# A decoder layer on one core: another order of the beginning, and three matmul chunks of the last layer moved into attention

## The edit

- Beginning: TensorE makes 6 and 5 transposes whose result is not used, before and behind the turn of the first x. The third weight group (its spread, `make`, `high`, `lower`) and the turn of the second x stand in step -2 instead of ahead of all steps and in step -1. Group 5 is prepared in step -1 instead of 0; `add_bias` stands at the end of steps 0 and 1.
- End: three chunks of batch 0 stand in the last attention steps (slots 373, 379, 384), and 13 chunks instead of 16 stand in the slots from 390 up to the last first product; behind it there are 8 as before, one at another slot. Scaling, mixing, adding and the final norm of batches 0 to 2 follow them. A table gives each chunk its bank, and each waits for the chunk that had that bank before.
- The chains of batches 1 and 2 begin 2 and 4 slots later; the preparation of the expert table has eight parts of TensorE work instead of four and other slots; the maximum of the gate-and-up weights is taken earlier.

```diff
--- before.py
+++ after.py
@@ -62,7 +62,7 @@
 
 def prep_step(c):
 
-    return FIRST - 1 if c < 3 else max(c - 5, -1) if c < 8 else c - 6 if c < 32 else c if c < 44 else c + 4
+    return FIRST - 1 if c < 3 else max(c - 6, -1) if c < 6 else c - 5 if c < 8 else c - 6 if c < 32 else c if c < 44 else c + 4
 
 
 def low_step(c):
@@ -87,7 +87,7 @@
 
 PER = 6
 X1_AT = [184, 196, 292, 388]
-CHAIN_AT = [190, 258, 326, 393]
+CHAIN_AT = [190, 260, 330, 393]
 STATS, RSTD, NORM = 0, 1, 4
 X1T, AMAX, SMOOTH, UNSMOOTH, SW, SX = 0, 2, 4, 6, 6, 8
 ROWS, ROWMAX, ROUND_AT, CLIP = 12, 14, 16, 18
@@ -115,21 +115,25 @@
     return [[CHAIN_AT[B - 1] + t for t in ts] for ts in tables]
 
 
-FFN_AT = behind((-3, -2, 1, 2, 4, 6, 13, 14), (18, 20, 21, 24, 27, 31, 34, 35), (38, 39, 41, 55, 56, 57, 64, 71),
+FFN_AT = behind((-20, -14, -9, -3, -2, 1, 2, 4), (6, 13, 14, 18, 20, 24, 27, 31), (38, 39, 41, 55, 56, 64, 71, 72),
                 (GATE[0] + 1,) * FS)
-SCALE_AT = behind((0, 1, 9, 10), (24, 25, 33, 36), (42, 43, 59, 60), (102, 103, 106, 107))
-ADD_AT = behind((3, 13), (27, 38), (50, 62), (105, 109))
-MIX_AT = behind((3, 7, 17, 26), (27, 29, 46, 50), (57, 61, 77, 78))
-TAKE_AT = behind((10, 28), (37, 51), (62, 79))
-STATS3_AT, RSTD3_AT, NORM3_AT = behind((80, 82, 102, 110), (81, 83, 103, 111), (88, 89, 106, 114))
+SCALE_AT = behind((-17, -11, 2, 9), (10, 17, 24, 33), (42, 43, 59, 66), (102, 103, 106, 107))
+ADD_AT = behind((-9, 13), (20, 36), (50, 69), (105, 109))
+MIX_AT = behind((-7, 0, 3, 7), (17, 22, 29, 34), (46, 57, 77, 78))
+TAKE_AT = behind((1, 18), (27, 50), (61, 79))
+STATS3_AT, RSTD3_AT, NORM3_AT = behind((36, 80, 102, 110), (51, 81, 103, 111), (88, 89, 106, 114))
+F_BANKS = [["qk", "v", "score", "ptp", "link", "o", "out0", "score"],
+           ["link", "o", "ptp", "out0", "link", "o", "score", "ptp"],
+           ["link", "o", "out0", "score", "link", "o", "ptp", "out0"],
+           ["score", "ptp", "o", "out0", "out1", "link", "v", "qk"]]
 STORE = 1
 
-IDX_TURN, MIX_TURN, ATOMS_MM, SAME_MM = 15, 20, 24, 34
+IDX_TURN, MIX_TURN, ATOMS_MM, SAME_MM = 15, 20, 24, 44
 ZERO_AT, FFN_IN = 12, 24
 WT_AT = [100, 108]
-SCATTER_AT = 51
-RAW_AT = 144
-WALL_AT = 157
+SCATTER_AT, SCATTER_BY = 63, 5
+RAW_AT = 145
+WALL_AT = 158
 
 
 def program(nc, a, out):
@@ -284,11 +288,9 @@
         def gate_bank(g, j):
             return flat(v_ps) if g == B - 1 and j else x2t_bank(g)
 
-        last_banks = [flat(score), flat(ptp), o_bank[:, :], flat(outs[0]), flat(outs[1]), link_ps[:, :],
-                      flat(v_ps), flat(qk_ps)]
-
+        banks = {"qk": flat(qk_ps), "v": flat(v_ps), "score": flat(score), "ptp": flat(ptp), "o": o_bank[:, :],
+                 "out0": flat(outs[0]), "out1": flat(outs[1]), "link": link_ps[:, :]}
         first_banks = [link_ps[:, :], flat(outs[0]), flat(outs[1])]
-        spare_banks = [flat(ptp), o_bank[:, :], flat(outs[0])]
 
         def of_scaled(g, f):
 
@@ -298,11 +300,12 @@
             return of_scaled(g, f) - HALF
 
         def f_bank(g, f):
-            if g == B - 1:
-                return last_banks[f]
-            if f % CHUNKS < HALF:
-                return flat(score) if f % CHUNKS else link_ps[:, :]
-            return spare_banks[of_mixed(g, f) % 3]
+            return banks[F_BANKS[g][f]]
+
+        def chunk_before(g, f):
+
+            past = [(a, b) for a in range(g + 1) for b in range(FS) if (a, b) < (g, f) and F_BANKS[a][b] == F_BANKS[g][f]]
+            return past[-1] if past else None
 
 
         consts = sem("consts")
@@ -590,7 +593,7 @@
                                                  ident[:, :], ALU.add)
                     ins.then_inc(i_added, 1)
                 for t in range(NS_TILES):
-                    if s == SCATTER_AT + PER * t:
+                    if s == SCATTER_AT + SCATTER_BY * t:
                         scatter(t)
                 for m in range(CHUNKS * KT):
                     if s == WALL_AT + 4 * m + 2:
@@ -625,18 +628,15 @@
                         power(2 + g, [t // 2])
 
             lower(0)
-            lower(2)
             for n in range(FIRST, STEPS + 1):
+                if n == FIRST + 1:
+                    lower(2)
                 for c in range(8, NG):
                     if low_step(c) == n and lowered_by(c) == "pool":
                         lower(c)
                 tail(PER * n)
                 if 0 <= n + 1 < STEPS:
                     normalise(n + 1)
-                if n == -1:
-                    add_bias(0)
-                if n == 0:
-                    add_bias(1)
                 tail(PER * n + 1)
                 tail(PER * n + 2)
                 tail(PER * n + 3)
@@ -644,6 +644,8 @@
                 for c in groups_at(n):
                     if c < 8 and lowered_by(c) == "pool":
                         lower(c)
+                if n in (0, 1):
+                    add_bias(n)
                 if n == 1:
                     pool.dma_start(idx_row[:, :], a["L0_ffn_mask_idx"].rearrange("(a n) -> a n", a=1)
                                    .broadcast_to([P, NS])).then_inc(rows_in, 16)
@@ -791,6 +793,9 @@
                 elif g < B - 1:
 
                     pe.wait_ge(dw_t_made, g + 1)
+                else:
+
+                    pe.wait_ge(f_scaled, HALF)
                 for k in range(KT):
                     for j in range(TB):
                         at = k * S + j * P
@@ -902,15 +907,19 @@
                         pe.wait_ge(gate_read, TB * (g + 1))
                     if g == 0 and f == 0:
 
+                        pe.wait_ge(qk_low, 2 * STEPS)
+                        pe.wait_ge(v_low, UNITS)
+                    if F_BANKS[g][f] == "link" and f == 4 and g == 0:
+
                         pe.wait_ge(dw_t_made, B)
-
-                    if c < HALF and (g or j):
-                        pe.wait_ge(f_scaled, of_scaled(g, f) - HALF + 1)
-                    elif c >= HALF and of_mixed(g, f) >= 3:
-                        pe.wait_ge(f_mixed, of_mixed(g, f) - 3 + 1)
-                    elif c >= HALF and of_mixed(g, f) == 2:
-
+                    if F_BANKS[g][f] == "out0" and g == 0:
                         pe.wait_ge(x1_made, B)
+                    if chunk_before(g, f):
+                        a, b = chunk_before(g, f)
+                        if b % CHUNKS < HALF:
+                            pe.wait_ge(f_scaled, of_scaled(a, b) + 1)
+                        else:
+                            pe.wait_ge(f_mixed, of_mixed(a, b) + 1)
                 elif f == 0:
                     pe.wait_ge(f_scaled, HALF * TB * g)
                     pe.wait_ge(f_mixed, HALF * TB * g)
@@ -940,19 +949,19 @@
                     pe.wait_ge(mix_made, 1)
                     pe.wait_ge(gates_exp, 1)
                     pe.transpose(link_ps[0:ATOMS, 0:EXPERTS], mix, ident[0:EXPERTS, 0:EXPERTS]).then_inc(mix_turned, 1)
-                for quarter in range(4):
-                    if s == ATOMS_MM + quarter:
-                        if quarter == 0:
+                for part8 in range(8):
+                    if s == ATOMS_MM + part8:
+                        if part8 == 0:
                             pe.wait_ge(atoms_in, 16)
                             pe.wait_ge(mix_read, 1)
-                        for t in range(4 * quarter, 4 * quarter + 4):
+                        for t in range(2 * part8, 2 * part8 + 2):
                             last = pe.matmul(link_ps[:, t * EXPERTS:(t + 1) * EXPERTS], atoms_sb[:, t * P:(t + 1) * P],
                                              mix_t, start=True, stop=True)
                         last.then_inc(deltas_made, 1)
-                    if s == SAME_MM + quarter:
-                        if quarter == 0:
+                    if s == SAME_MM + part8:
+                        if part8 == 0:
                             pe.wait_ge(scaled_made, 1)
-                        for t in range(4 * quarter, 4 * quarter + 4):
+                        for t in range(2 * part8, 2 * part8 + 2):
                             last = pe.matmul(link_ps[:, t * EXPERTS:(t + 1) * EXPERTS], same[:, t, :],
                                              scaled[:, t * EXPERTS:(t + 1) * EXPERTS], start=True, stop=True)
                         last.then_inc(sums_made, 1)
@@ -1003,17 +1012,25 @@
                         if s == FFN_AT[g][f]:
                             chunk(g, f)
 
+            def keep_busy(times):
+
+                for _ in range(times):
+                    pe.transpose(flat(v_ps)[:, 0:P], ident[:, :], ident[:, :])
+
             pe.wait_ge(consts, 2)
+            keep_busy(6)
             turn_x(0, flat(score))
+            keep_busy(5)
             pe.wait_ge(blocks_made, 3)
             pe.wait_ge(blocks_in, 16 * STAGES)
-            for c in range(STAGES):
+            for c in range(2):
                 pe.matmul(first_banks[c], blocks, block_rows[:, c, :], start=True, stop=True).then_inc(spread_first, 1)
             pe.wait_ge(b_in, 48)
```

(27 more changed lines are left out.)

## The computation

```python
x = layernorm(x + attention(x))        # 16 heads of 128; weights are 4-bit codes times block scales
x = layernorm(x + xattn(x, guw, dw))   # per batch: two int8-quantised products with silu between
x = layernorm(x + ffn(x))              # 8 experts, top 2, sparse deltas on a shared W

def attention(x):
    q, k, v = (x @ (codes[m] * repeat(scales[m], 32)) + b[m] for m in "qkv")
    p = softmax(q @ k.T / sqrt(128))
    return (p @ v) @ wo + bo

def smooth_quant_linear(x, w):         # used twice in xattn
    s = sqrt(amax(|x|, 0) / amax(|w|, 0))
    xq, wq = round_int8(x / s), round_int8(w * s)
    return xq @ wq.T * x_scale * w_scale.T

def ffn(x):
    rw, top = top2_softmax(x @ gate_w.T)
    # deltas: 2048 values per expert, scattered to places mask_idx of a 256 x 256 matrix
    return x @ W.T + sum_k rw[k] * (x @ delta[top[k]].T)
```

## Where the time went without the edit

| | before |
|---|---|
| time, median of 3 (lowest to highest) | 460.72 us (459.81 to 461.65) |
| the profiled execution: its time, its span | 458.85 us, 457.1 us |
| TensorE busy, whole span | 421.5 us (92%) |
| VectorE, ScalarE, GpSimd busy | 75%, 64%, 55% |
| TensorE busy in 0 to 10 us, 10 to 20 us | 5.10 us, 7.63 us |
| TensorE busy in 390 to 400, 400 to 410 us | 9.17 us, 10.00 us |
| TensorE busy and granted clock in 430 to 440 us | 5.34 us, 0.56 |

### Profiler output for the unedited kernel

One profiled execution on the slowest core, in us unless ns is written; L12 is line 12 of the kernel. 1 busy time (PEld: TensorE's weight loads), 2 busy tenths in 40 slices (PEclk: granted clock), 3 DMA queues, 4 the chain that ended last, 5 costly groups with the idle time before them and its releaser, 6 DMA issues.

```text
span 457.1 us, 9065 instructions
## 1 busy us (share of the span) xinstructions
PE 421.5 (92%) x3127; PEld 394.9 (86%) x3127; DVE 341.2 (75%) x792; ACT 293.2 (64%) x760; POOL 250.7 (55%) x326
## 2 busy tenths in 40 slices
PE   5779999899999999999999999999999987999684
PEld 2768999799999999999989999989899986787473
DVE  1376946988887876778879878799889875675766
ACT  2275534577777679987778778778769764453421
POOL 5184423499988776877445463055575432724333
PEclk9998979999999999999999999999999998999869
DMA  4517899345565666001333341026423000000011
GB/s 137 138 52 230 190 132 239 94 87 111 115 108 118 139 176 210 2 1 47 94 95 114 113 106 27 1 70 102 122 66 93 2 1 0 1 1 0 2 47 46
DMA packets 41171, 39.21 MB, mean 86 GB/s; under 512 B 7165, under 2 KB 39645, under 8 KB 40669
## 3 DMA queue, kind: packets, MB, share of 16 engines
q1 hardware_dynamic: 38120, 36.62, 33.2%
q0 software_dynamic: 2624, 1.72, 2.3%
q10 hardware_dynamic: 380, 0.30, 0.2%
HBM read 35.39 MB, written 3.22 MB: 84 GB/s over the span
## 4 chain that ended last, share of the span: by engine, by line
PE 59%; DVE 15%; ACT 9%; POOL 8%; issue 7%; DMA 1%; ACTq 0%; POOLq 0%; DVEq 0%
PE qk_ps L658 5%; PE qk_ps L660 4%; PE qk_ps L659 4%; PE ptp L717 4%; PE out_ps L658 3%; PE score L658 3%; PE score L659 3%; PE score L660 3%; PE o_ps L658 3%; PE o_ps L660 3%; PE o_ps L659 3%; PE out_ps L660 3%; PE out_ps L659 3%; PE v_ps L658 2%; PE v_ps L659 2%
## 5 line engine op out<-in xcount | busy, mean ns | idle before, releaser
L516 POOL TENSOR_SCALAR prob<-prob,rinv 128x256 f32<-128x256 f32 x128 | 82.2, 678 | 114.5 <-DVE rinv L1315 114.4
L503 POOL TENSOR_TENSOR w_lo<-code,w_hi 128x512 fp32r<-128x512 f32 x55 | 79.8, 1453 | 29.8 <-ACT w_hi L1060 29.5
L658 PE MATMUL qk_ps<-xt_hi,w_hi 128*128 128x256 f32 x256 | 79.4, 310 | 6.7 <-DVE qk_lo L1321 3.0
L1321 DVE SCALAR_TENSOR_TENSOR qk_lo<-qk_ps,bias,qk_hi 128x256 fp32r<-128x256 f32 x128 | 55.8, 477 | 24.7 <-ACT qk_hi L1091 24.2
L660 PE MATMUL qk_ps<-xt_hi,w_lo 128*128 128x256 f32 x256 | 73.5, 287 | 0.0
L659 PE MATMUL qk_ps<-xt_lo,w_hi 128*128 128x256 f32 x256 | 73.4, 287 | 0.0
L1099 ACT ACTIVATE o_hi<-o_ps,bias 128x256 fp32r<-128x256 f32 x64 | 30.5, 477 | 58.2 <-PE o_ps L660 58.0
L1081 ACT ACTIVATE prob<-score,negmax 128x256 f32<-128x256 f32 x128 | 59.9, 478 | 7.6 <-DVE negmax L1333 7.4
L1091 ACT ACTIVATE qk_hi<-qk_ps,bias 128x256 fp32r<-128x256 f32 x128 | 54.0, 477 | 14.9 <-PE qk_ps L660 14.7
L658 PEld LDWEIGHTS qk_ps<-xt_hi,w_hi 128*128 128x128 f32 x256 | 49.8, 194 | 8.3 <-DVE qk_lo L1321 4.0
L1333 DVE TENSOR_REDUCE negmax<-score 128x2 f32<-128x512 f32 x64 | 43.6, 682 | 10.6 <-PE score L660 10.0
(11 more groups left out here) (302 smaller groups left out, 1288.2 us busy)
## 6 DMA issues: line engine op xcount, KB each, us to landing
code<-in_L_attn_wq_codes SPq DMA_DIRECT2D x14, 256.0 KB, 2.6
code<-in_L_attn_wv_codes SPq DMA_DIRECT2D x14, 256.0 KB, 2.6
code<-in_L_attn_wo_codes SPq DMA_DIRECT2D x14, 256.0 KB, 2.8
scal<-in_L_attn_wo_scales SPq DMA_DIRECT2D x56, 64.0 KB, 2.5
scal<-in_L_attn_wq_scales SPq DMA_DIRECT2D x52, 64.0 KB, 3.6
code<-in_L_attn_wk_codes SPq DMA_DIRECT2D x13, 256.0 KB, 2.7
scal<-in_L_attn_wk_scales SPq DMA_DIRECT2D x52, 64.0 KB, 3.7
scal<-in_L_attn_wv_scales SPq DMA_DIRECT2D x52, 64.0 KB, 3.4
```

The lines of the kernel that those rows point to most:

```text
L503: pool.tensor_tensor(weights(c, w_lo_sb), code[c % STAGES][:, :], weights(c, w_hi_sb).bitcast(F32), ALU.subtract).then_inc(w_lo["pool"], 1)
L516: pool.tensor_scalar(prob[n % 2][:, q, :], prob[n % 2][:, q, :], rinv[n % 2][:, q:q + 1], 1.0, ALU.mult, ALU.mult).then_inc(prob_made, 1)
L658: pe.matmul(dst, lh, rh, start=start, stop=False)
L1321: dve.scalar_tensor_tensor(qk_lo[n % 2][:, m, :], qk_ps[:, m, :], bias[:, at:at + 1], qk_hi[n % 2][:, m, :].bitcast(F32), ALU.add, ALU.sub ...
```

## Measured

Slower: a run takes 4.4% more time than it did.

| | before | after |
|---|---|---|
| time, median of 4 (lowest to highest) | 460.26 us (458.60 to 461.65) | 481.27 us (478.94 to 487.44) |
| ratio, 95% interval | | 1.0441 (1.0378 to 1.0505) |
| the profiled execution: time, span | 458.85 us, 457.1 us | 487.44 us, 485.7 us |
| TensorE busy | 421.5 us (92%) | 431.4 us (89%) |

The change makes the kernel 4.4% slower. The profiled execution of the changed kernel, 487.44 us, is a slow run, which the ratio leaves out (the other three took 478.94, 480.30 and 482.25 us), so its differences are some microseconds larger than those of the times.

A forecast was written before the change was run, and what follows sets the result against it. The prediction took TensorE to bound the kernel almost everywhere except at both ends, where it waits on chains through other engines. It summed 460.7 - 3.5 (beginning) - 3.7 (end) = 453.5 us, between 449.5 and 457.5.

The forecast's parts named there:

- the middle only has small pieces moved and I count it as nothing: Between the two ends of the kernel: only small pieces are moved, counted as no gain and no loss.
- The end: Tail and last attention steps: fewer chunks ahead of the last first product and GpSimd's addition moved, 3.7 us gained.
- Three chunks fewer ahead of the last first product: Ahead of that product TensorE is saturated; each chunk costs six matmuls, 1.4 us, so three fewer gain 4.2 us.
- about 1 us for the same chunks in the last attention steps: Last attention steps: the chunks fill TensorE's idle 1.27 and 2.17 us for o_lo; what does not fit costs this.
- 0.5 us for GpSimd's addition: The 1.30 us addition of chunks leaves the way of the last batch's balance; mostly overlapped, so 0.5 us gained.
- Behind the first product the chain is latency and moves along unchanged: After the last first product: the remaining chain keeps its length, so time gained ahead of the product stays gained.
- the sentence on the other side: Slower case, about 463 us, chance 0.06: last steps stretched 4 us, later weights 3 us, later batch-2 chain 3 us.
- The beginning: Start of the kernel: TensorE's waits on chains through other engines shrink, 3.5 us gained.
- 1.4 us: Beginning: TensorE's wait for the second batch's xt_lo goes away, its work falling into the first qk_lo wait.
- most of 1.8 us: Beginning: most of TensorE's wait for w_lo goes, as group 5's no longer stands behind a GpSimd bias addition.
- half a microsecond back: Beginning: group 2's weights are made later and can hold the first v projection about this long, a cost.
- The two forecast waits: Beginning: TensorE's waits for the second batch's xt_lo, 1.4 us, and w_lo, 1.8 us, were to go or mostly go.

## Afterwards

### Why the prediction was wrong

The prediction was 453.5 us, 7 us faster; the measured time is 481.27 us, 21 us slower than before (460.26 us). Two parts of the change are enough for it. The scatters every 5 slots, alone in the kernel before, give the ratio 1.0236 (1.0162 to 1.0309); the new end alone gives 1.0194 (1.0153 to 1.0234); their product is 1.0435, and the whole change gives 1.0441 (1.0378 to 1.0505).

**The step that failed first: "the middle only has small pieces moved and I count it as nothing".** The main cause of the slowdown is there. Sixteen indirect scatters of the expert table were issued by GpSimd once per attention step (6 slots) and now come every 5 slots. GpSimd works in order, and each scatter waits in its queue until the one before has landed (median 4.1 us from issue before and 3.9 us in the changed kernel). With one scatter per step a lowering and a normalisation always lie between two of them, and over all 16 GpSimd waits 2.4 us for landings. With 5 slots the scatters wander through the step; where only one of these two lies between two scatters, GpSimd stands still for up to 2.8 us; in the profiled execution of the changed kernel (487.44 us) the waits come to 13.1 us. Behind them stands the normalisation of the probabilities, for which TensorE waits 9.9 us there instead of 2.1. With nothing but the spacing changed in the kernel before, GpSimd waited 8.8 us for landings and TensorE 6.3 us for the normalisation. The waits are not the whole loss: in that kernel the steps in question took 9.1 us longer, of which TensorE idled 5.1 us and was 4.0 us longer at the same 574 matmuls. Its granted clock was 0.96 over these steps instead of 1.00, which makes about 3 us of the 4.0 (an estimate: 0.04 of 77.4 us), and it was low right behind the two longest of these waits (0.57 in 107 to 111 us, behind 1.84 us, and 0.63 in 161 to 165 us, behind 2.21 us). Changing only the 6 to a 5 in the kernel before made it 10 us slower (468.44 against 458.23 us); going back to one scatter per step in the changed kernel took the ratio from 1.0441 to 1.0310, 6 us, with about 5 us of that edit's own costs still in it. The spacing also puts the same 16 scatters into fewer steps; no run separates that from their wandering, but of the six waits in the trace of the changed kernel, 1.6 to 2.8 us each, five stand where only a lowering or only a normalisation lies between two scatters. A sign of the danger stood in the profile before: GpSimd was busy 76 of 90 us in this stretch (90 to 180 us), while its 55% over the span looks harmless.

In the trace of the changed kernel a scatter is a bar of 1.59 us on GpSimd, and it lands 3.9 us after issue (medians). The Trainium skill, page "Perfetto Trace Analysis", section "DMA Instruction — SWDGE (GPSIMD)", says that the profiler ends such an instruction when its descriptors are generated and not when the data has moved. The trace agrees: the bar covers 1.59 of the 3.9 us to the landing for which the next scatter waits.

**The end: predicted a gain of 3.7 us, measured a loss of 9 us.** Its pieces:
- Three chunks fewer ahead of the last first product, predicted at 4.2 us, less about 1 us for the same chunks in the last attention steps, and 0.5 us for GpSimd's addition: 3.7 us net. With the new end but the chains at their old slots, the product came 3.2 us earlier after the last turn of probabilities, and step 61 to that turn took 8.1 us instead of 7.5, so 2.6 us net. The mechanism was right, the size too large. The terms can't be told apart more finely, because two of the three moved chunks run behind the last turn: one chunk fewer lies between turn and product, TensorE's waits for o_lo there fell from 2.4 to 0.8 us, and the granted clock, 0.57 in 383 to 387 us of the kernel before, right behind its wait of 2.17 us, stayed at 1.00.
- "Behind the first product the chain is latency and moves along unchanged" is the step that failed. What follows the product is VectorE's dequantisation, and VectorE works in order as well. Before, it needed 3.0 us from the start of batch 2's routing and then idled 3.71 us until the product came. That was room for a product 3.2 us earlier, but the change filled it: a mixing (1.00 us) and the statistics of batch 0 (1.0 us; their slot was moved 44 slots forward, right ahead of the dequantisation) now stand there too, and with longer pieces of the routing VectorE is busy for 5.9 us without a gap. The dequantisation came 38.3 us after the last turn against 38.5, so the 3.2 us were lost.
- The later chains of batches 1 and 2 had no term in the sum, only a place in the sentence on the other side (3 us). They are the main cause of the loss at the end: with them back at their old slots the new end was 0.4% slower than before instead of 1.9%. Half of it lies in attention: steps 10 to 61 took 276.7 us with the later chains and 273.3 us without, and for one q_t of ScalarE TensorE waits 1.28 us, where it had waited 0.22 us. That the cause is a shift that isn't a multiple of 6, which puts the pieces elsewhere in the step, is an argument; a shift by whole steps wasn't run. The other half, 3.7 us, lies between the last turn and the dequantisation, and most of it ahead of the product: that came 37.2 us after the turn instead of 34.6, with a wait of TensorE of 1.8 us for ScalarE's x and a granted clock of 0.51 right behind it.

```profile
395.05 1.10 PE L803 MATMUL v_ps<-ident,x 128*128 128x128 f32 x4 [1.81 <-ACT x L1168]
```

```profile
395.00:398.50 3.50, 3.45 (x10) 2.89 (x11) 0.85 (x2) 1.30 (x3) 1.09 (x3) 0.51 0.01 2
```

The remaining 1.1 of the 3.7 us are routing and statistics on VectorE between product and dequantisation (4.8 us instead of 3.75). With the later chains alone in the kernel before, only the loss in attention appeared (4 us).

**The beginning: predicted a gain of 3.5 us, measured none** (467.28 us with the new beginning, 467.29 us without, the new end and the scatters of the kernel before in both; each from four executions, so to within about 2.5 us). The terms that were named, 1.4 us, most of 1.8 us and half a microsecond back, come to 2.7 us at most; for the rest of the 3.5 no size was given. The two forecast waits did disappear, and the pair of traces shows step 2 starting 2 us earlier (38.09 against 40.11 us). What took it back is seen only in part. The weights of group 5 are now asked for in step -1, before their scales have landed; VectorE waits for them, and qk_lo behind it comes late. These are VectorE and TensorE of the changed kernel:

```profile
26.66 1.29 DVE L1313 TENSOR_TENSOR code<-code,scal 128x512 f32<-128x512 f32 x1 [1.23 <-DMA scal<-in_L_attn_wk_scales]
```

```profile
28.80 0.39 PE L660 MATMUL qk_ps<-xt_hi,w_hi 128*128 128x256 f32 x1 [1.92 <-DVE qk_lo L1338]
```

By step 10 the lead of 2 us in that pair is 0.9 us. TensorE idled less in between with the new beginning, 3.7 us instead of 4.9, but its matmuls took 2.4 us longer, at a granted clock of 0.89 instead of 0.91. Each trace is one execution, and the time from step 2 to step 10 lies between 55.1 and 60.9 us over the eight traces, whatever the kernel, so how the rest went isn't settled; the measured sum, nothing, is.

**What stays open.** The products at slot 44 with the longest wait of the changed trace beside them (8.05 us in step 6) looked like a second cause, and no run tested them alone. With them back at slot 34 and all of the table's preparation as before, the kernel was 4 us (by the medians) to 5.8 us (by the ratios) faster than with only one scatter per step, and 5.3 us of costs that belong to that other edit stand against that; so nothing is left for them, to within about 2 us. The extra transposes at the start weren't tested alone either; the matmuls fall from 0.41 to 0.28 us at 19.7 us in the changed kernel, before at 21.6 us, and the total of the beginning includes it.

### What to carry to other kernels

In a software pipeline whose engines work in order, give a background task the period of the pipeline and choose its place in the step: another period puts it in turn at every place of the step, also right ahead of the piece that the bottleneck waits for. Here 5 slots instead of 6 cost 10 us, and chains moved by 2 and 4 slots cost 4 us. A wait inside a queue (here for a landing scatter) is invisible as long as enough other work lies in front of it, so before pieces are moved, look at the busy share of that engine in that stretch and not over the span. And when a queue ahead of a chain is shortened, look up how long the next engine had been idle when the result came (3.71 us here) and what the change puts into that idle time: work moved there eats the gain. Count a wait of the bottleneck with the lower clock that can follow it.

### What was not expected of the hardware

The same transfers at the same place differed much from one execution to the next: the zeroing of the table took 18.7 to 24.2 us to land over eight traces, and VectorE's wait for the output weights' scales beside it ran from 1.8 to 11.0 us. No run shows why. Losses read from single traces in such a stretch have to be confirmed by timed runs.
